# Moving the rotary-table products from GpSimd to VectorE and reordering the end of the memory stage

### What is the reference?

```python
x = x + mixer(layernorm(x))          # first stage
x = x + ffn(layernorm(x))            # second stage, two layers with local attention

# inside mixer
u = silu(conv(xn)) * sigmoid(xn @ gate_w.T + gate_b)
inp = u @ state_in_w.T;   s = decay * s + inp           # scan over the tokens
long = s_seq @ state_out_w.T
...                                                     # reads of the memory, by buckets
attn = softmax(scores);   read = einsum(attn, vals);    mem_read = reads @ mem_out_w.T
y = x + gl * long + gm * mem_read
out = y + silu(rms_norm(y) @ mlp_up_w.T + mlp_up_b) @ mlp_down_w.T + mlp_down_b

# inside ffn, each layer
q = l2norm(q) * qs;   k = l2norm(k) * ksc
q = q * cos * scale + rotate_half(q) * sin * scale      # k likewise, with 1 / scale
```

### What does the change do?

The four table products leave GpSimd's stream and come as `rotary_tables` on VectorE, behind `values(1)`. `y_normalised(0)` goes ahead of `values(1)`. ScalarE computes the second group's exponentials ahead of the copy of the last `long` window. In `memory_out` the identity products of the first two windows of a group are issued ahead of the transposes of the read values.

```diff
                 def memory_out(g):
+                    def long_term(w):
+                        bank = d_unit("mem", w)[:, 0:D]
+                        a_emptied("long", w)
+                        nc.tensor.matmul(bank, Id[:], XN[:, w, :], start=True, stop=False)
+
+                    for w in MLP_GROUPS[g][:RING]:
+                        long_term(w)
                     pe.wait_ge(rdv_done, g + 1)
                     bank = a_unit("rvT", g)
...
                     for i, w in enumerate(MLP_GROUPS[g]):
-                        bank = d_unit("mem", w)[:, 0:D]
-                        a_emptied("long", w)
-                        nc.tensor.matmul(bank, Id[:], XN[:, w, :], start=True, stop=False)
-                        nc.tensor.matmul(bank, RVT[:, i * P:(i + 1) * P], MemO[:], start=False, stop=True).then_inc(d_ready, 1)
+                        if i >= RING:
+                            long_term(w)
+                        nc.tensor.matmul(d_unit("mem", w)[:, 0:D], RVT[:, i * P:(i + 1) * P], MemO[:], start=False, stop=True).then_inc(d_ready, 1)
...
                 squares(0)
+                read_weights(1)
                 long(LONG_LAST)
-                read_weights(1)
                 warm(ACT.Silu)
...
-                pool.wait_ge(s_tab, 3 * 16)
-                pool.wait_ge(kvm_done, H * ASSOC)
-                for layer in range(DEPTH):
-                    for swap, tab in enumerate((sh.Cs, sh.Ss)):
-                        nc.gpsimd.tensor_tensor(sh.Tab[layer][swap][:], tab[:], bcast(sh.Qs[:, layer, swap], 0, NW + 1), ALU.mult)
...
+                def rotary_tables():
+                    dve.wait_ge(s_tab, 3 * 16)
+                    for layer in range(DEPTH):
+                        for swap, tab in enumerate((sh.Cs, sh.Ss)):
+                            nc.vector.tensor_tensor(sh.Tab[layer][swap][:], tab[:], bcast(sh.Qs[:, layer, swap], 0, NW + 1), ALU.mult)
...
                 y_mean_squares(0)
+                y_normalised(0)
                 values(1)
-                y_normalised(0)
+                rotary_tables()
                 y_complete(1)
```

### What does the profiler show before the change?

The page is one execution under the profiler, slowest core; times in us unless marked ns, Lnnn a source line. Parts: engine busy times, 40 slices in busy tenths (PEclk is TensorE's granted clock), DMA queues, the critical chain, the costliest instruction groups (busy, mean ns, idle before and its releaser), DMA issues.

```text
span 433.3 us, 6344 instructions; the slowest of 8 cores (420.2 to 433.5 us)
## 1 busy us (share of the span) xinstructions
PE 362.3 (84%) x2236; PEld 288.1 (66%) x2236; DVE 282.2 (65%) x648; ACT 214.7 (50%) x523; POOL 124.0 (29%) x100
## 2 busy tenths in 40 slices
PE   1859919699598999987999978999978898879987
PEld 0414707586355668875887857988866677768786
DVE  5759999965334224399797654574479997654734
ACT  0664493032344241075767747444446677884441
POOL 3000074000431004666435010213365535012220
PEclk9989878899799888887888878888989999999999
DMA  6910060220005100210045040000000000000000
GB/s 147 289 33 3 0 183 13 74 72 2 0 0 120 60 0 1 70 45 2 0 111 172 6 121 7 8 0 2 2 1 0 2 2 8 6 8 12 14 26 25
DMA packets 14319, 17.85 MB, mean 41 GB/s; under 512 B 1474, under 2 KB 12716, under 8 KB 14288
## 3 DMA queue, kind: packets, MB, share of 16 engines
q1 hardware_dynamic: 14288, 17.45, 14.7%
HBM read 16.13 MB, written 0.66 MB: 39 GB/s over the span
## 4 chain that ended last, share of the span: by engine, by line
PE 40%; DVE 16%; issue 7%; ACT 4%; POOL 1%; DVEq 0%; ACTq 0%; POOLq 0%
PE qk_ps L1398 6%; PE d_ps L1422 6%; PE a_ps L1407 4%; PE o_ps L1490 4%; PE d_ps L1541 3%; PE d_ps L1512 3%; PE a_ps L1429 3%; PE a_ps L1398 3%; DVE SM L1791 3%; PE d_ps L1465 2%; DVE HT L1869 2%; PE d_ps L1407 2%; PE a_ps L1391 2%; ACT SM L1590 2%; PE a_ps L1477 2%
## 5 line engine op out<-in xcount | busy, mean ns | idle before, releaser
L1661 POOL TENSOR_TENSOR Rn<-Ssum,Half 128x16 f32<-128x16 f32 (+1 forms) x11 | 30.8, 2796 | 78.4 <-DVE Ssum L1768 78.4
L1590 ACT ACTIVATE SM<-SM,Nb 128x256 f32<-128x256 f32 (+1 forms) x80 | 38.8, 492 | 14.6 <-DVE Nb L1791 14.4
L1398 PE MATMUL qk_ps<-Wqkv,XT 128*128 128x512 f32 x126 | 37.5, 454 | 8.8 <-DVE XT L1756 8.0
L1398 PEld LDWEIGHTS qk_ps<-Wqkv,XT 128*128 128x128 f32 x126 | 27.0, 220 | 15.9 <-issue 10.2
L1791 DVE CUSTOM_DVE_ANT_0 SM<-d_ps,Mk 128x256 f32<-128x256 f32 (+1 forms) x80 | 28.0, 406 | 9.0 <-PE d_ps L1465 9.0
L438 PE MATMUL m_a_ps<-m_Comb,SS 128*128 128x256 f32 x96 | 23.0, 399 | 10.6 <-DVE SS L789 10.6
L1671 POOL TENSOR_TENSOR Rd<-Ve,Half 128x1 f32<-128x1 f32 x10 | 5.5, 555 | 91.4 <-DVE Ve L1851 91.4
L1556 ACT ACTIVATE PT<-a_ps 128x512 f32<-128x512 f32 (+1 forms) x40 | 21.2, 573 | 14.8 <-PE a_ps L1477 14.8
L438 PEld LDWEIGHTS m_a_ps<-m_Comb,SS 128*128 128x128 f32 x96 | 19.0, 201 | 14.0 <-DVE SS L789 11.0
L1465 PE MATMUL d_ps<-KT,QT 64*128 64x128 f32 x304 | 24.8, 306 | 3.4 <-DVE x_out L1883 2.2
L1490 PE MATMUL o_ps<-PT,V 128*64 128x128 f32 x304 | 23.3, 300 | 4.7 <-ACT PT L1556 4.7
(11 more groups left out here) (220 smaller groups left out, 855.2 us busy)
## 6 DMA issues: line engine op xcount, KB each, us to landing
Stage<-wqkv SPq DMA_DIRECT2D x2, 1536.0 KB, 8.7
W1Stage<-w SPq DMA_DIRECT2D x2, 1364.0 KB, 10.1
Stage<-w SPq DMA_DIRECT2D x2, 640.0 KB
m_X<-x SPq DMA_DIRECT2D x8, 128.0 KB, 3.5
MixerMlp<-state_in SPq DMA_DIRECT2D x1, 1024.0 KB, 8.9
MixerMlp<-state_out_t SPq DMA_DIRECT2D x1, 1024.0 KB, 11.3
MixerMlp<-up_wt SPq DMA_DIRECT2D x1, 1024.0 KB, 6.8
MixerMlp<-down_wt SPq DMA_DIRECT2D x1, 1024.0 KB, 10.0
```

What stands on the lines that cost most here:

```text
L1398: last = nc.tensor.matmul(bank, lhs[x][c], Wqkv[y][:, c, part * INNER:(part + 1) * INNER], start=(c == 0 and (x, y) == HIGH_LOW[0]), stop= ...
L1590: last = nc.scalar.activation(s, s, ACT.Exp, bias=Nb[:, two(w), 2 * u + i:2 * u + i + 1], scale=-1.0, accum_out=Rs[:, two(w), head:head + 1])
L1661: nc.gpsimd.tensor_tensor(Rn[:, heads(w)], Ssum[:, heads(w)], Half[:, heads(w)], ALU.pow).then_inc(rn_done, 1)
```

### How long did it take before?

| what | before |
|---|---|
| time, median of 3 runs | 433.22 us (432.08 to 444.95) |
| the profiled execution | 435.51 us; span of its slowest core, core 3, 433.5 us |
| spans and granted clocks of cores 0, 3, 7 | 420.2 us at 0.963; 433.5 us at 0.890; 431.2 us at 0.925 |
| busy TensorE, VectorE, ScalarE, GpSimd | 362.3, 282.2, 214.7, 124.0 us |
| GpSimd's four table products (L737) | start at 56.59, 60.18, 63.92 and 67.69 us; the last takes 2.78 us |
| a 128x768 f32 sum on VectorE (L922) | 0.96 us |
| VectorE idle before `y_complete(1)` (L956) | 8.63 us, until 122.83 us |
| first two MLP products (L348, x8) | 4.18 us from 116.27 us |
| the other six MLP products (L348, x24) | 6.09 us from 125.16 us |
| the feed-forward part begins | near 133.3 us |

### What did the forecast say?

VectorE was taken to set the pace in the middle of the mixer. Gains of 5.9 + 3.5 + 0.5 - 0.5 + 0.5 = 9.9 us took 433.2 us to 423.3 us, range 419.5 to 429.5.

### What happened to the run time?

Faster: a run takes 3.8% less time than it did.

The kernel after takes 416.47 us (median of 4, 414.41 to 418.09) where the kernel before takes 433.36 us on the same chip: the ratio is 0.962, with a 95% interval of 0.955 to 0.969. That is 16.9 us less.

The account below looks back on a forecast made before the run.

Parts of the forecast that it names:

- VectorE beside GpSimd: Middle of the mixer: scans and a chain product lose 6.2 us while GpSimd multiplies the tables; 5.9 us counted as gain.
- The normalisation at once: End of the first group: normalisation runs once its scale is ready, ScalarE's table load then holding the transposes' emptying; about 3.5 us gained.
- The table products on VectorE: Before the second completion: four products, about 3.8 us, fit inside VectorE's idle 8.63 us; completion may slip by 0.5 us.
- The identity products ahead: In the mixer's memory output: identity products issued earlier fill small gaps on TensorE, gaining at most 0.5 us.
- The clock behind the shorter pause: Start of the MLP: its first two products may run faster after a shorter pause, worth 0.5 us on average.
- The sum: Whole kernel: 5.9 + 3.5 + 0.5 - 0.5 + 0.5 = 9.9 us gained, nearly all before 133.3 us.
- The rival: Feed-forward part: denser mixer lowers TensorE's clock; 0.03 costs about 13 us, ending near 436; slower by over 2%: 0.04.

### Why was the prediction right in direction and too small?

The kernel went from 433.4 to 416.5 us, 16.9 us faster; 423.3 us, 9.9 us faster, was forecast. The direction was right. The size was wrong, and one term of the sum made most of the difference: what TensorE's clock gives back at the end of the mixer.

The main cause of the outcome has three parts. GpSimd's table products no longer slow VectorE (6.0 us on core 0). The first group's normalisation no longer waits for the second group's values (3.4 us). And with its wait goes a pause of 4.6 us of TensorE, behind which its clock had stood at half for 7 us on some cores and 20 us on others. That pause was filled by itself, in the kernel before, with products that nothing reads and with no shorter wait. The slowest core then went from 431.2 to 421.5 us, and the kernel from about 433.5 to 424.2. The slowest core is the longest span among the eight; the kernel's time lies some 2 us above it. From the transposes behind the pause to the end of the mixer a core with the long stretch had needed 25.1 us, one with the short stretch 19.7, and both needed 17.2 with the pause filled: the clock had cost 7.9 and 2.5 us. As an estimate from these figures, a core with the long stretch had 6.0 + 3.4 + 7.9 = 17.3 us to gain, and the slowest core gained about 16.

**VectorE beside GpSimd, 5.9 us: right.** The forecast was that three scans, a product and a fourth scan lose 6.2 us while GpSimd works and that 5.9 reach the path. They take 6.65, 1.20 and 2.29 us now instead of 9.77, 2.77 and 3.78, and on core 0 the one-hot weights behind them start at 70.0 instead of 76.0 us (3.9 to 6.8 us sooner on the eight cores). With the tables moved alone those times are the same to 0.01 us, and with the order changed alone they stay as before. The Trainium skill ("SBUF — State Buffer", section "Who interferes with whom") says that a VectorE instruction with two inputs in SBUF contends with a GpSimd instruction that reads SBUF. The trace agrees on who is slowed. The section also calls that contention "an exclusive lock". Here three scans together lost 3.1 us, less than one GpSimd product of 3.6 to 3.8 us takes, so no scan was held up for a whole product, and the measurement decides.

**The normalisation at once instead of behind the second group's values, 3.5 us: right on a core at equal clock.** From the ready scale to the first copy of the transposes it took 5.76 us before (108.75 to 114.51) and takes 2.33 us now (102.47 to 104.80 on core 0): 3.4 us less. The table load does hold that copy, as was forecast.

**The table products on VectorE, hidden in its idle time at a cost of at most 0.5 us: right, and the slip did not come.** They took 0.95 us each, ended at 111.71 us, and VectorE still waited 1.02 us behind them.

**The identity products ahead, at most 0.5 us: not seen.** Without them and without the early exponentials, but with the tables moved and the normalisation early, the kernel took 413.94 and 415.09 us, no more than the whole change.

**The clock behind the shorter pause, "worth 0.5 us on average": this step failed.** The forecast was that the first MLP products may run faster. It was sized on one core's row, two MLP products in 4.18 us where six took 6.09 us. On core 0 they take 3.68 us now, so there the 0.5 us came; but with the pause filled they took 2.18 us, and that core had come back to full clock after about 7 us. Four of the eight cores of the same execution had not: core 5 had a granted clock of 0.50 from 115 to 135 us and left the mixer at 141.6 us, where core 0 left it at 133.4 (2.8 of these 8.2 us had arisen ahead of the transposes, 5.4 behind). The metric is the slowest of eight, so the term should have been read from the cores that leave the mixer last. It measured 7.7 us on core 5 when the pause alone was filled (141.6 to 133.9 us), and 9.7 us on the slowest core of an execution. The spans of before hinted at it: cores 4 to 7 had 426 to 431 us at clocks of 0.925 to 0.944, core 0 had 420.2 us at 0.963.

**The sum.** Core 0 went from 420.2 to 410.6 us, 9.6 us against the 9.9 forecast. That it fits so well is partly luck: its mixer became 10.7 us shorter and its feed-forward part 1.1 us longer, and the fastest core of an execution gained 11.8 us (420.0 to 408.2, medians). For the slowest core the sum lacked the clock. The parts do not simply add up, since they share the pause: against 430 or 431 us for the slowest core, the tables alone are worth 6 to 7 us, the order alone 11 to 13, and the whole change about 16.

**The rival, a denser mixer that lowers the clock of the feed-forward part to end at 436 us: did not come.** From the first MLP-down product to the end core 0 took 286.8 us before and 287.9 us after, and every core of the profiled execution after had a mean clock of 0.958 or more. The 13 us between cores 3 and 0 that the rival leaned on did not arise in the mixer either: both left it at 133.4 us. Its price was also too high by its own rows: 0.073 of clock went with 13 us, so 0.03 would cost 5 to 6 us and not 13, which from 423.3 us ends near 429.

What stays open: why the same pause of 4.6 us leaves one core at half clock for 7 us and another for 20. Both kinds run the same instructions, and the kind moves from core to core between executions. The length of the pause alone does not decide it: with only the tables moved, three cores had 20 us at half clock behind pauses of 3.7 to 3.8 us, and four cores with pauses of 4.7 us had 7 to 10.

### What carries over to other kernels?

On several cores the slowest one is timed, and a pause of TensorE of a few microseconds can cost very different amounts on each. Before sizing a change, see where each core leaves the stage in question, and read the rows of the last one with its granted clock. A pause's price can be measured alone by filling it with products that nothing reads: here that told 7.7 us of clock, on a core that leaves the mixer late, from the 3.4 us of the wait. And work given to an idle GpSimd is not free where VectorE sets the pace.

### What did the runs show that I had not expected?

- A pause of 4.6 us left a granted clock of 0.50 for 20 us on four of eight cores (0.50 to 0.54 from 115 to 135 us), though TensorE was busy 17.17 of those 20 us on core 5 and had been busy 12.26 of the 16 us before.
- Nine useless products made the slowest core faster, from 431.2 to 421.5 us.
- With the whole change but the early normalisation, pauses of 1.6 to 3.0 us instead of 4.6 left no core of the profiled execution with the long stretch. One execution does not show that such pauses never do.
- The table products take 0.95 us each on VectorE and took 2.8 to 3.8 us on GpSimd, so they cost VectorE less as its own work (3.6 us from 108.16 to 111.71, in its idle time) than as its neighbour's (6.2 us on the path).
